# Cross attention: fp32 value products, the last three of each group moved into the next turn, sums turned before they are inverted, and a new order on VectorE

### What is the reference?

```python
qp = einsum('bld,ed->ble', q, Wq)
scores = einsum('bld,bmd->blm', qp, kv)          # kv: 16 x 64 x 128
idx = argmax(scores, axis=-1)
mem = take_along_axis(kv, idx[..., None], axis=1)
mk, mv = split(einsum('bld,ed->ble', mem, Wkv), 2, axis=-1)
logits = einsum('bhld,bmd->bhlm', qh, mk) / sqrt(8)   # 16 heads of 8
out = einsum('bhlm,bmd->bhld', softmax(logits), mv)
return einsum('bld,ed->ble', out, Wc)
```

### What does the change do?

- The exponentials stay fp32 in eight buffers; `prob_hi` and `prob_lo` are gone. Each value product is one fp32 product for each batch, in place of three in fp32r.
- The value products of the last three pairs of a group run in the next turn, between its `log_max` products (`TAIL = 3`).
- The denominators are turned on TensorE (`turn_sums`), one column for each head is inverted (128 x 64 in place of 128 x 512), widened on ScalarE (`cross_widen`) and turned back (`turn_inverses`). One multiplication takes the place of two; ScalarE now copies the sums out as well.
- The four blocks of `keys` are written by four ScalarE activations in place of one VectorE multiplication. The scale of the keys is folded into `used` and `kbar`, two steps on 128 x 64 become two on 128 x 128, and the value windows are written directly.
- On VectorE the scores' search and `cross_chosen` stand ahead of the residual, `cross_stats` behind the maxima's subtraction; on TensorE the scores stand ahead of the maxima's products and the projection between the value products.
- The routing of the experts counts on one semaphore in place of twelve (left out below, as are the buffers).

```diff
-PROBS, EXPS = 5, 3
+PROBS = 8
+TAIL = 3
...
 MEMORY_AT = 0
+PROJECT_AT = 2
...
-        val_hi = [own(f"val_hi{n}", [P, GB, VCOLS], F32R) for n in range(2)]
-        val_lo = [own(f"val_lo{n}", [P, GB, VCOLS], F32R) for n in range(2)]
+        vals = [own(f"vals{n}", [P, GB, VCOLS]) for n in range(2)]
...
             def cross_pool(i):
                 n1, n2 = i - 1, i - 2
                 if i.real:
@@ -834,11 +840,8 @@
                 if (i + 1).real:
                     cross_rows(i + 1)
                     cross_norm_in(i + 1)
-                for p in range(XPAIRS):
-                    if n1.real:
-                        prob_low(n1, p)
-                    if i.real and p == QUERIES_AT:
-                        cross_queries_low(i)
+                if i.real:
+                    cross_queries_low(i)
                 if n2.real and not is_group(n2, last_group):
                     for step in range(3):
                         cross_norm_out(n2, step)
@@ -936,6 +939,15 @@
...
+
+            def cross_blocks(i):
+
+                if i.reg is None and i.off == 0:
+                    act.wait_ge(cx["quad"], 4)
+                act.wait_ge(cx["key"], i.done(KEY_STEPS))
+                for h in range(QUAD):
+                    ins = act.activation(keys[i.slot(2)][:, :, h, :], key_parts[:].bitcast(F32), ACT.Copy, scale=quad_rows[:, h:h + 1])
+                ins.then_inc(cx["keys"], 1)
...
                         act.wait_ge(s_y2lo, n2.done())
@@ -1015,7 +1028,14 @@
                 act.wait_ge(cx["pv"], n.done(XPAIRS, (1 + upper) * (XPAIRS // 2)))
                 if upper == 0 and (n - 1).real:
                     act.wait_ge(cx["proj"], (n - 1).done())
+                act.activation(xo_raw[rows, :], sums[rows, :], ACT.Copy)
                 act.activation(xo_t[rows, :], sums[weights, :], ACT.Copy).then_inc(cx["den"], 1)
+
+            def cross_widen(n):
+
+                act.wait_ge(cx["rden"], n.done())
+                act.activation(den_wide[:].rearrange("p t (h d) -> p t h d", d=XD),
+                               den_rec[:].unsqueeze(3).to_broadcast([P, GT, XH, XD]), ACT.Copy).then_inc(cx["dwide"], 1)
...
                     cross_queries_out(i)
+                if (i - 2).real and not is_group(i - 2, last_group):
+                    cross_widen(i - 2)
+                if i.real:
                     cross_queries_high(i)
                 if n.real:
...
-                        if p >= EXPS:
-                            act.wait_ge(cx["plo"], n.done(XPAIRS, p - EXPS + 1))
-                        act.activation(prob_t[p % EXPS][:], bank[:, 2 + p % 4, :], ACT.Exp).then_inc(cx["exp"], 1)
-                        act.wait_ge(cx["exp"], n.done(XPAIRS, p + 1))
-                        act.activation(prob_hi[p % PROBS][:], prob_t[p % EXPS][:], ACT.Copy).then_inc(cx["phi"], 1)
+                        act.activation(prob_t[p % PROBS][:], bank[:, 2 + p % 4, :], ACT.Exp).then_inc(cx["exp"], 1)
                         if routes_first(i) and p == ROUTE_AT:
                             expert_in_act(first_group, 1)
                 if n.real:
                     cross_weights_out(n, 0)
+                if i.real:
+                    cross_blocks(i)
...
+                if i.reg is None and i.off == 0:
+                    cross_constants()
                 dve.wait_ge(cx["kv"], i.done())
                 dve.tensor_copy(cnt[:], cnt_ps(i))
-                dve.tensor_copy(cnt_col[:], cntcol_ps(i)[:, :, 0]).then_inc(cx["cnt"], 1)
+                dve.tensor_tensor(cnt_half[:], cntcol_ps(i)[:, :, 0:1].to_broadcast([P, GB, 2]),
+                                  half[:].unsqueeze(1).to_broadcast([P, GB, 2]), ALU.mult).then_inc(cx["cnt"], 1)
+                dve.tensor_scalar(used[:], cnt_ps(i), 1.0, KEY_SCALE, ALU.min, ALU.mult).then_inc(cx["used"], 1)
                 dve.wait_ge(cx["cnt"], i.done())
-                dve.tensor_scalar(used[:], cnt[:], 1.0, None, ALU.min).then_inc(cx["used"], 1)
                 dve.tensor_tensor(kcnt[:], krep_ps(i), cnt[:], ALU.mult).then_inc(cx["key"], 1)
+
+                counts = cnt_half[:].unsqueeze(3).to_broadcast([P, GB, 2, XD])
+                seen = val_ps(i).unsqueeze(2).to_broadcast([P, GB, 2, XD])
+                hi = vals[i.slot(2)]
+                for at in (VALUES, VALUES_AGAIN):
+                    dve.tensor_tensor(hi[:, :, at:at + VW].rearrange("p b (m d) -> p b m d", m=2), seen, counts, ALU.mult)
+
                 dve.wait_ge(cx["key"], i.done(KEY_STEPS, 1))
                 dve.tensor_reduce(ksums[:], kcnt[:], AX.X, ALU.add).then_inc(cx["key"], 1)
+                dve.tensor_copy(hi[:, :, COUNTS:COUNTS + VW].rearrange("p b (m d) -> p b m d", m=2), counts).then_inc(cx["vals"], 1)
                 dve.wait_ge(cx["key"], i.done(KEY_STEPS, 2))
-                dve.tensor_scalar(kbar[:], ksums[:], 1.0 / SEQ, None, ALU.mult).then_inc(cx["key"], 1)
+                dve.tensor_tensor(kbar[:], ksums[:].unsqueeze(1).to_broadcast([P, 2, GB]), mean_scale[:], ALU.mult).then_inc(cx["key"], 1)
                 dve.wait_ge(cx["key"], i.done(KEY_STEPS, 3))
                 dve.wait_ge(cx["used"], i.done())
                 for b in range(GB):
-                    ins = dve.scalar_tensor_tensor(kdif[:, b, :], krep_ps(i)[:, b, :], kbar[:, b:b + 1], used[:, b, :],
+                    ins = dve.scalar_tensor_tensor(kdif[:, b, :], krep_ps(i)[:, b, :], kbar[:, 0, b:b + 1], used[:, b, :],
                                                    ALU.subtract, ALU.mult)
                 ins.then_inc(cx["key"], 1)
             def cross_keys_values(i):
                 dve.wait_ge(cx["key"], i.done(KEY_STEPS, 4))
-                for b in range(GB):
-                    ins = dve.tensor_scalar(kdif[:, b, :], kdif[:, b, :], kbar[:, b:b + 1],
-                                            float(np.float32(1.0) / np.sqrt(XD).astype(np.float32)), ALU.add, ALU.mult)
-                ins.then_inc(cx["key"], 1)
-
-                for b in range(GB):
-                    for m in range(2):
-                        ins = dve.tensor_scalar(val[:, b, m, :], val_ps(i)[:, b, :], cnt_col[:, b:b + 1], half[:, m:m + 1],
-                                                ALU.mult, ALU.mult)
-                ins.then_inc(cx["val"], 1)
+                if (i - 1).real:
+                    dve.wait_ge(cx["keys"], (i - 1).done())
+                mean = kbar[:, 1, :].unsqueeze(2).to_broadcast([P, GB, CTX])
+                dve.tensor_tensor(kcnt[:], kdif[:], mean, ALU.add)
+                dve.tensor_tensor(key_parts[:], kdif[:], mean, ALU.add).then_inc(cx["key"], 1)
                 dve.wait_ge(cx["key"], i.done(KEY_STEPS, 5))
-                dve.tensor_copy(key_parts[:], kdif[:]).then_inc(cx["key"], 1)
-                dve.wait_ge(cx["key"], i.done(KEY_STEPS, 6))
                 low = slice(2 * QROWS, P)
-                dve.tensor_tensor(key_parts[low], kdif[low], key_parts[low].bitcast(F32), ALU.subtract).then_inc(cx["key"], 1)
-
-            def cross_blocks(i):
-
-                if i.reg is None and i.off == 0:
-                    dve.tensor_reduce(quad_rows[:], head_rows[:].rearrange("p (j h) -> p h j", h=QUAD), AX.X, ALU.add).then_inc(cx["quad"], 1)
-                    dve.wait_ge(cx["quad"], 1)
-                    dve.memset(quad_rows[STACKED * QROWS:P, :], 0.0).then_inc(cx["quad"], 1)
-                    dve.wait_ge(cx["quad"], 2)
-                dve.wait_ge(cx["key"], i.done(KEY_STEPS))
-                dve.tensor_tensor(keys[i.slot(2)][:], key_parts[:].bitcast(F32).unsqueeze(2).to_broadcast([P, GB, QUAD, CTX]),
-                                  quad_rows[:].unsqueeze(1).unsqueeze(3).to_broadcast([P, GB, QUAD, CTX]), ALU.mult).then_inc(cx["keys"], 1)
-
-            def cross_windows(i):
-
-                if i.reg is None and i.off == 0:
-                    dve.wait_ge(cx["zero"], 6)
-                hi, lo = val_hi[i.slot(2)], val_lo[i.slot(2)]
-                dve.tensor_tensor(hi[:, :, COUNTS:COUNTS + VW].rearrange("p b (m d) -> p b m d", m=2),
-                                  half[:].unsqueeze(1).unsqueeze(3).to_broadcast([P, GB, 2, XD]),
-                                  cnt_col[:].unsqueeze(2).unsqueeze(3).to_broadcast([P, GB, 2, XD]), ALU.mult)
-                dve.wait_ge(cx["val"], i.done())
-                flat = val[:].rearrange("p b m d -> p b (m d)")
-                for at in (VALUES, VALUES_AGAIN):
-                    ins = dve.tensor_copy(hi[:, :, at:at + VW], flat)
-                ins.then_inc(cx["vals"], 1)
-                dve.wait_ge(cx["vals"], i.done(2, 1))
-                for at in (VALUES, VALUES_AGAIN):
-                    ins = dve.tensor_tensor(lo[:, :, at:at + VW], flat, hi[:, :, at:at + VW].bitcast(F32), ALU.subtract)
-                ins.then_inc(cx["vals"], 1)
...
-            def inverse(n, b):
-
-                dve.wait_ge(cx["den"], n.done(2))
-                cols = slice(b * SEQ, (b + 1) * SEQ)
```

(166 more changed lines are left out.)

67 lines of the change are left out of this document (38 added, 29 removed).

### What did one profiled run look like?

One profiled execution on the slowest core, in us unless ns is written; L12 is line 12 of the kernel. 1 busy time (PEld: TensorE's weight loads), 2 busy tenths in 40 slices (PEclk: granted clock), 3 DMA queues, 4 the chain that ended last, 5 costly groups with the idle time before them and its releaser, 6 DMA issues.

```text
span 1205.6 us, 22713 instructions
## 1 busy us (share of the span) xinstructions
PE 1110.9 (92%) x7064; PEld 964.7 (80%) x7064; DVE 931.3 (77%) x2639; ACT 717.6 (60%) x1312; POOL 838.3 (70%) x875
## 2 busy tenths in 40 slices
PE   4899999999999999999998788888799999999996
PEld 3799989989998998999987666767667777777774
DVE  3787788778788788787777699998777777777774
ACT  3566566656666566666656546455556666656653
POOL 5787777777787787787774568786466566656664
PEclk9999999999999999999999889799899999999998
DMA  8300000010000000000000111111033333333432
GB/s 246 91 1 2 3 26 2 1 29 1 2 27 1 1 1 27 2 2 1 1 2 14 41 27 36 31 39 27 6 129 108 116 107 124 108 116 103 125 107 62
DMA packets 43773, 57.07 MB, mean 47 GB/s; under 512 B 6856, under 2 KB 20112, under 8 KB 43664
## 3 DMA queue, kind: packets, MB, share of 16 engines
q1 hardware_dynamic: 43664, 55.74, 15.4%
HBM read 46.80 MB, written 2.62 MB: 41 GB/s over the span
## 4 chain that ended last, share of the span: by engine, by line
PE 59%; DVE 23%; issue 7%; POOL 4%; ACT 4%; DMA 2%; SPq 1%; DVEq 0%; POOLq 0%; ACTq 0%
PE bank L1686 14%; PE bank L1543 9%; PE bank L1545 8%; PE bank L1544 8%; PE bank L1538 5%; PE bank L1676 4%; DVE bank L1500 3%; PE bank L1662 3%; POOL gated L858 3%; DVE xo_t L1379 2%; DVE hmax L1372 2%; PE bank L1654 2%; DVE eh_lo L1511 2%; PE bank L1707 1%; ACT eh_hi L1087 1%
## 5 line engine op out<-in xcount | busy, mean ns | idle before, releaser
L858 POOL TENSOR_TENSOR gated<-silu,spread 128x512 f32<-128x512 f32 x128 | 165.0, 1291 | 126.7 <-ACT silu L1097 106.8
L707 POOL TENSOR_TENSOR y_lo<-y,y_hi 128x512 fp32r<-128x512 f32 x96 | 122.6, 1277 | 118.3 <-ACT y_hi L910 118.3
L1686 PE MATMUL bank<-w,hid 128*128 128x128 f32 x1536 | 186.8, 275 | 2.5 <-DVE hid L1153 1.9
L1686 PEld LDWEIGHTS bank<-w,hid 128*128 128x128 f32 x1536 | 178.9, 192 | 3.9 <-DVE hid L1153 2.7
L917 ACT ACTIVATE leaky<-bank 128x512 f32<-128x512 f32 x192 | 114.7, 598 | 87.8 <-PE bank L1545 80.8
L1511 DVE TENSOR_TENSOR eh_lo<-bank,eh_hi 128x512 fp32r<-128x512 f32 x136 | 93.5, 687 | 66.8 <-ACT eh_hi L1087 66.3
L1153 DVE TENSOR_TENSOR hid<-bank,leaky 128x512 f32<-128x512 f32 x192 | 129.5, 679 | 2.8 <-ACT leaky L917 2.3
L908 ACT ACTIVATE y<-bank,ln_cols 128x512 f32<-128x512 f32 x96 | 75.2, 783 | 83.4 <-PE bank L1538 82.0
L1097 ACT ACTIVATE silu<-bank 128x512 f32<-128x512 f32 x136 | 81.4, 598 | 67.6 <-PE bank L1545 65.5
L1543 PE MATMUL bank<-y_hi,w_hi 128*128 128x512 f32 x240 | 104.3, 435 | 11.3 <-POOL y_lo L707 5.0
L1087 ACT ACTIVATE eh_hi<-bank 128x512 fp32r<-128x512 f32 x136 | 81.3, 598 | 51.8 <-DVE bank L1500 48.4
(11 more groups left out here) (255 smaller groups left out, 3349.5 us busy)
## 6 DMA issues: line engine op xcount, KB each, us to landing
spread<-comb_rows SPq DMA_DIRECT2D x256, 128.0 KB, 2.9
q_stack<-qp_hi SPq DMA_DIRECT2D x64, 64.0 KB, 2.0
q_stack<-qp_lo SPq DMA_DIRECT2D x32, 64.0 KB, 2.0
out_x<-final SPq DMA_DIRECT2D x8, 256.0 KB, 2.8
w_in<-in_L_attn_w SPq DMA_DIRECT2D x6, 256.0 KB, 2.6
w<-in_L_attn_w SPq DMA_DIRECT2D x6, 256.0 KB, 3.4
ctx_rows<-in_ctx SPq DMA_DIRECT2D x1, 512.0 KB, 11.3
comb_rows<-comb_t SPq DMA_DIRECT2D x8, 64.0 KB, 1.6
```

The lines of the kernel that those rows point to most:

```text
L707: pool.tensor_tensor(lo[:], y[:], hi[:].bitcast(F32), ALU.subtract).then_inc(s_lo, 1)
L858: pool.tensor_tensor(gated[:, at, :], silu[:, at, :], spread[:, p % SPREADS, :], ALU.mult).then_inc(mx["gated"], 1)
L1686: ins = pe.matmul(res_ps[:, t, :], hid[:, c, t * P:(t + 1) * P], w_2[par(n3)][:, c, :], start=(c == 0), stop=(c == FC - 1))
```

### What were the times without the change?

| | before |
|---|---|
| median of three runs | 1210.89 us |
| the profiled execution | 1207.3 us, span 1205.6 us |
| busy, TensorE (PE) / VectorE (DVE) | 92% / 77% |
| busy, ScalarE (ACT) / GpSimd (POOL) | 60% / 70% |
| mean granted clock of TensorE | 0.975 |
| first and last of the eight `hmax_t` subtractions (L1404), one in each group's turn | 675.5 and 852.6 us |

### Faster or slower?

New time over old: 0.9869, so faster.

The changed kernel takes 1194.28 us (median of four runs, 1193.16 to 1195.08) against 1211.01 before: ratio 0.9869, interval 0.9842 to 0.9895. The profiled execution has a span of 1191.4 us, 14.2 less than before.

The account below looks back on a forecast made before the run. VectorE was taken to set the cross attention's turn of 24.4 us; a new chain of about 21 us saves 3.4, times seven, plus some 3 at the stage's ends: 27 off 1210.9, so 1184 us, range 1170 to 1200.

Parts of the forecast that it names:

- VectorE's shorter program: Cross attention: VectorE, busy 23.2 of 24.4 us a turn, falls by some 8 us to 15.
- 3 from the ends of the stage: Ends of the cross attention stage: some 3 us gained on top of the seven turns' savings.
- the fp32 value products as a cost on TensorE: Cross attention: one fp32 product costs about 0.46 us, three fp32r ones 0.36; sixteen add 1.6 us a turn.
- the dropped split of the exponentials: Cross attention: splitting the exponentials leaves ScalarE and GpSimd; no size was given.
- the `kdif` pair: VectorE's chain: two steps of 2.60 us become 128 x 128 additions of some 0.3 each, so 2.0 go.
- the `keys` block: VectorE's chain: the block of 1.48 us moves to ScalarE.
- The chain of the new turn: Cross attention: a turn becomes a chain through all engines of about 21 us, 3.4 less.
- from key parts to keys: End of the turn: ScalarE's key blocks, behind its copies of the sums, take 2 us.
- The turn before: Cross attention before the change: a turn of 24.4 us, set by VectorE.
- The moved products: Tail products among the maxima: about 8.5 us up to the subtracted maxima, 0.8 more than before.
- The prediction's own terms for TensorE: Cross attention: TensorE's 20.5 us gain 1.6 from products and about 1 from transposes; stated 21 to 22, part overlapping.
- The way it saw to a slower kernel: Cross attention: TensorE's clock falls, new waits lengthen each turn to 25.5 us, giving 1219 us; slower had chance 0.03.

### Why was the prediction right and where it was not?

The prediction was 1184 us, with a range of 1170 to 1200 that holds the measured 1194.3. The direction was right; the reason given for it, VectorE's shorter program, was not what carried it, and to that extent the number is luck. Forecast were 24 us from seven turns and 3 from the ends of the stage; the profiled executions show 16.9 and a loss of 2.7.

**The main cause.** The prediction priced the fp32 value products as a cost on TensorE and let the dropped split of the exponentials free ScalarE and GpSimd without giving that any value. This step failed. With the fp32 products alone in the kernel before, the time was 1194.7 us, ratio 0.9869: as much as the whole change brought, whose other parts add up to nothing (VectorE's relief with the new order brought 9.8 us more, the moved products took 9.4 back). With the fp32 products undone and everything else of the change but the moved products kept, it was 1220.3 us, slower than before. The main cause is that a product of fp32 data needs no splitting: GpSimd's eight subtractions a turn, 10 us of its time, and ScalarE's eight copies fall away. Giving GpSimd the same load back, with no engine waiting for its results, returned 7.6 of the 16 us. It works through VectorE, whose small instructions that read SBUF took up to several times as long while GpSimd's subtractions ran: from the counts to the keys VectorE took 6.9 us a turn before, 5.2 with fp32 products alone and 6.2 with the load given back, and that is nearly all by which the turn fell (1.7 us) and grew again (1.1). Why the true split stretches these steps by 1.7 us and the substitute load by 1.0 was not tried.

**VectorE's shorter chain.** The prediction took 8 us a turn off VectorE and drew the turn's gain of 3.4 from that. The relief is there: busy time fell from 139.6 to 95.4 us in the same 150, some 8 us a turn. But part of what was counted was not VectorE's own. The prediction read 2.60 us for the `kdif` pair (two scalings of the keys) and 1.48 for the `keys` block in one turn; the means over seven turns are 1.83 and 0.92, and 0.85 and 0.69 with VectorE's instructions unchanged and the split gone. The relief and the new order are worth something only after the split is gone: from 1194.7 to 1184.9 us, without the moved products. With the split they gave 1220.3, and 1212.2 with the next group's statistics back ahead of the maxima's subtraction.

**The chain of the new turn.** The prediction summed 21 us; it is 22.9. By piece, in the trace of after: maxima to their subtraction 9.0 (forecast 8.5), statistics to one-hot 5.4 (5.5), memory products 1.8 (1.7), counts to key parts 2.7 (3.5), but from key parts to keys 3.7 where 2 stood. The term that was too small is this last one. It counted ScalarE's copies of the sums and not the 1.35 us in which ScalarE waits for the products of the fourth pair before it can make them. With the keys written ahead of the copies the turn was 21.1 us and the kernel took 1179.1.

**The turn before.** 24.4 us were read from one turn; the mean of seven is 25.3. The new turn is 1.9 us longer than forecast, but the old one was 0.9 longer too, so the saving per turn, 2.4 us, misses the forecast 3.4 by only 1.0. That is luck.

**The moved products.** The prediction put the value products that run in the next turn at 0.8 us a turn among the maxima and saw no more in them. With all products in their own turn it was 0.9 us shorter and the kernel took 1184.9 us: moved, they delayed the third maximum (4.3 us after TensorE's first product with the keys in place of 3.1), while TensorE waited up to 1.76 us for keys at the place they had left.

**The ends of the stage.** Forecast was a gain of 3 us; the stretch from the last maxima to the end grew by 3.2. TensorE's wait for the experts' weights there rose from 2.3 to 5.7 us. With the last three pairs' products back in their own turn it was 3.1, and the stretch 2.7 us shorter: that much of the 3.2 goes with the moved products.

**TensorE.** An fp32 product of 256 columns was put at 0.46 us; four take 1.73, so 0.43 each. The prediction's own terms for TensorE, 20.5 us a turn and 1.6 and 1 on top, give 23.1 and not the 21 to 22 it stated; measured were 19.4, at the full clock. The way it saw to a slower kernel, a clock that falls under denser products, did not come: the granted clock in the stretch 700 to 850 us rose from 0.89 to 1.00.

### What carries over to other kernels?

Before an engine's busy time is taken as its own, look at what else runs: where an instruction's maximum is several times its minimum at the same shape, see whether another engine's instruction starts and ends with the long ones. Take the mean of all turns and not one turn. Price a dropped helper step by what it does to the engines beside it, not only by the idle engine it leaves. When work is moved to fill one wait, look at what it covered where it was; and put the instruction that the next turn waits for ahead of copies that wait for something else.

### What did the runs show of the hardware?

VectorE's instructions at one shape and line, minimum, median and maximum in ns, in the trace of before:

```profile
L1242 DVE TENSOR_SCALAR kdif<-kdif,kbar x16: 246/734/1353, 655.6 to 840.3; 128x64 f32<-128x64 f32 x16
...
L1279 DVE CAST val_hi<-val x16: 166/175/1270, 663.2 to 845.3; 128x32 fp32r<-128x32 f32 x16
...
L1248 DVE TENSOR_SCALAR val<-bank,cnt_col,half x32: 268/274/281, 656.0 to 842.1; 128x8 f32<-128x8 f32 x32
```

And in the kernel before with fp32 products alone:

```profile
L1229 DVE TENSOR_SCALAR kdif<-kdif,kbar x16: 241/248/1180, 656.7 to 830.4; 128x64 f32<-128x64 f32 x16
```

The two whose tensor input lies in SBUF grow to 5.5 and 7.7 times their shortest; the one whose tensor input lies in PSUM (`bank`) never leaves 268 to 281 ns, though 24 of its 32 instructions ran wholly beside a GpSimd instruction of over 1 us. The median of `kdif` falls from 734 to 248 ns when GpSimd's splits go. The delay shows as length of the VectorE instruction, not as idle time ahead of it, and it ends where the GpSimd instruction beside it ends: the pair at 839.02 took 2.60 us beside two subtractions from 839.03 that took 2.54. GpSimd in the trace of before:

```profile
839.03 2.54 POOL L828 TENSOR_TENSOR prob_lo<-prob_t,prob_hi 128x512 fp32r<-128x512 f32 x2 [1.36 <-ACT prob_hi L1049]
...
842.78 1.04 POOL L818 TENSOR_TENSOR xres<-xres,cmv 128x512 f32<-128x512 f32 x1
```

Not only the splits do this: the 1180 ns of `kdif` without them stand beside a GpSimd addition of 1.27 us from 710.67, and the 1.48 us of `keys` at 842.88 beside the normalising step just shown. The Trainium skill, page "SBUF — State Buffer", section "Who interferes with whom", says that a VectorE instruction with two SBUF inputs contends with a GpSimd instruction that reads SBUF, and that one in a two-port mode, which copies, casts and scalar operations can enter, contends with GpSimd for a shared pair of ports that the first to issue holds for its whole instruction. The traces agree: the seven longest `kdif` instructions, 1.32 to 1.35 us, each run beside one whole subtraction, and the PSUM reader shown has no delay.

The granted clock was not expected either: 0.89 in the stretch 700 to 850 before, where TensorE's longest wait in a turn was 0.7 to 2.0 us, mostly for VectorE, and 1.00 after, where the longest was 1.6 to 1.8 us. In the trace of before the fp32r products at 812 us, after two waits of 1.03 us, start 0.22 us apart in place of 0.12: the granted clock is 0.5 from 811.8 to 815.2, the lower level, 1.2 GHz.

```profile
806.62 1.13 PE L1771 MATMUL bank<-xw_t,xo_t 128*128 128x128 f32 x8 [1.03 <-DVE xo_t L1413]
809.98 0.63 PE L1593 MATMUL bank<-hot,ones 128*128 128x64 f32 x4 [1.03 <-DVE hot L1214]
...
812.12 0.42 PE L1762 MATMUL bank<-prob_hi,val_hi 128*128 128x256 f32 x1
812.34 0.41 PE L1763 MATMUL bank<-prob_hi,val_lo 128*128 128x256 f32 x1
```

What makes the difference between the two kernels was not tried. The clock does not order the kernels: with three fp32r parts and no moved products it was 0.97, and that kernel took 1220.3 us.
